# Two chained cross-channel layers: layer 1's row factors loaded last, branches moved within PE's code, a halved last chunk

## What was changed

Five edits. The row factors of layer 1 are sent after the last chunk of x, behind a wait for the chunk two before the end, and not between chunks 7 and 8; DVE makes layer 1's row matrices later to match. Nearly every one of the 26 branches in PE's program stands one or two products v later. One of the four warm-up products of PE is left out. The last fill of rows1 signals after each half, its second half writes to banks 6 and 7, and its add and its store are done in two halves.

```diff
--- before.py
+++ after.py
@@ -43,7 +43,7 @@
 LEFTS = FACTORS + 1
 VALUES = LEFTS * CH + RANK * CH * CH
 DMA = 16
-WARM_UP = 4
+WARM_UP = 3
 
 BLOCK_WORDS = 256
 AHEAD = 2
@@ -63,12 +63,12 @@
 WEIGHTS = tuple((step, batch) for step in ("rows0", "columns0", "columns1", "rows1") for batch in range(BATCHES))
 
 BLOCK_IN = (
-    ("rows0", 1, 3), ("rows0", 2, 6), ("rows0", 4, 5), ("rows0", 6, 1), ("rows0", 8, 0),
-    ("rows0", 9, 7), ("rows0", 11, 3), ("rows0", 13, 3), ("rows0", 14, 6), ("columns0", 1, 2),
-    ("columns1", 1, 2), ("columns1", 3, 1), ("columns1", 5, 1), ("columns1", 7, 0), ("columns0", 11, 2),
-    ("columns0", 13, 1), ("columns0", 15, 1), ("columns1", 15, 3), ("rows1", 1, 7), ("rows1", 3, 7),
-    ("rows1", 5, 7), ("rows1", 7, 7), ("rows1", 9, 7), ("rows1", 11, 6), ("rows1", 13, 6),
-    ("rows1", 15, 6))
+    ("rows0", 1, 4), ("rows0", 3, 0), ("rows0", 4, 6), ("rows0", 6, 2), ("rows0", 8, 1),
+    ("rows0", 9, 7), ("rows0", 11, 4), ("rows0", 13, 4), ("rows0", 15, 0), ("columns0", 1, 3),
+    ("columns1", 1, 3), ("columns1", 3, 3), ("columns1", 5, 2), ("columns1", 7, 1), ("columns1", 9, 0),
+    ("columns0", 13, 2), ("columns0", 15, 2), ("rows1", 0, 1), ("rows1", 2, 1), ("rows1", 4, 0),
+    ("rows1", 6, 0), ("rows1", 8, 0), ("rows1", 10, 0), ("rows1", 12, 0), ("rows1", 14, 0),
+    ("rows1", 15, 7))
 BLOCKS = len(BLOCK_IN)
 
 ACT_SPREADS = {("rows0", 0): 4, ("rows0", 1): 4, ("columns0", 0): 4, ("columns0", 1): 2, ("columns1", 0): 4,
@@ -230,17 +230,22 @@
                 load_x(3)
                 sp.dma_start(F[:, 1].rearrange("q f p k n -> q (f p k n)"), col_factors[1]
                              ).then_inc(factors_loaded[1], DMA)
-                for j in range(4, 8):
+                for j in range(4, CHUNKS):
                     load_x(j)
+                sp.wait_ge(x_loaded[CHUNKS - IN_FLIGHT], DMA)
                 sp.dma_start(RF[:, 1], row_factors[1]).then_inc(row_factors_loaded[1], DMA)
-                for j in range(8, CHUNKS):
-                    load_x(j)
-
-                for j in range(CHUNKS):
+
+                for j in range(CHUNKS - 1):
                     wait_dve_done(sp, ("rows1", j))
                     sp.dma_start(out[j], X[:, CHUNK2 * j:CHUNK2 * (j + 1)].rearrange("q a s c -> q (a s c)")
                                  ).then_inc(stored, DMA)
-                sp.wait_ge(stored, DMA * CHUNKS)
+                for half in range(CHUNK2):
+                    sp.wait_ge(dve_done, len(DVE_FILLS) + half)
+                    size = FLAT // CHUNK2
+                    sp.dma_start(out[CHUNKS - 1, :, size * half:size * (half + 1)],
+                                 X[:, CHUNK2 * (CHUNKS - 1) + half].rearrange("q s c -> q (s c)")
+                                 ).then_inc(stored, DMA)
+                sp.wait_ge(stored, DMA * (CHUNKS + 1))
 
             @block.gpsimd
             def _(pool):
@@ -421,6 +426,14 @@
                         src = rows_of(first)
                     nc.vector.tensor_tensor(dst, src, dst, ALU.add).then_inc(dve_done, 1)
 
+                def add_half(half):
+
+                    dve.wait_ge(full, len(FILL_ORDER) + half)
+                    dst = XH[:, :, CHUNK2 * (FILLS - 1) + half].rearrange("q k s c -> q k (s c)")
+                    first = MAKE_BANK if half else banks_of(("rows1", FILLS - 1))
+                    src = rows_of(first)[:, :, half]
+                    nc.vector.tensor_tensor(dst, src, dst, ALU.add).then_inc(dve_done, 1)
+
                 dve.wait_ge(ident_step, 2)
                 nc.vector.tensor_reduce(delta_rows[:, :], ident[:, :].rearrange("q (h n b) -> q n h b", h=2, n=CH),
                                         AX.XY, ALU.add).then_inc(masks_ready, 1)
@@ -447,12 +460,12 @@
                 spread_columns("columns0", 1)
                 add_diagonal("columns1", 0)
                 spread_rows("rows0", 3)
-                make_rows(1)
                 spread_columns("columns1", 1)
                 add_diagonal("columns0", 1)
                 spread_columns("columns0", 2)
                 spread_columns("columns0", 3)
                 add_diagonal("columns1", 1)
+                make_rows(1)
                 wait_act_done(dve, ("rows0", FILLS - 1))
                 for n in range(FILLS):
                     add("columns0", n)
@@ -468,8 +481,10 @@
                         spread_rows("rows1", 2)
                 spread_rows("rows1", 3)
                 wait_act_done(dve, ("columns1", FILLS - 1))
-                for n in range(FILLS):
+                for n in range(FILLS - 1):
                     add("rows1", n)
+                add_half(0)
+                add_half(1)
 
             @block.tensor
             def _(pe):
@@ -498,13 +513,15 @@
                     for v in range(NEAR):
                         a, c = divmod(v, PAIR)
                         pair = CHUNK2 * n + a
+                        if (step, n, a) == ("rows1", FILLS - 1, 1):
+                            banks = rows_of(MAKE_BANK).rearrange("q b a (s c) -> q b a s c", c=PAIR)
                         for i, j in QUADRANTS:
                             at = slice(HALF * i, HALF * (i + 1))
                             moving = XH[at, j, pair, :, c] if step == "rows0" else Y[at, j, pair, :, c]
                             last = nc.tensor.matmul(banks[HALF * j:HALF * (j + 1), i, a, :, c],
                                                     weights[at, (NEAR * n + v) % BATCH], moving,
                                                     start=True, stop=True)
-                        if v == NEAR - 1:
+                        if v == NEAR - 1 or (step, n, v) == ("rows1", FILLS - 1, NEAR // 2 - 1):
                             last.then_inc(full, 1)
                         after((step, n), v)
 
```

## The program it belongs to

```python
def layer(x, w, qw1, qw2, kw1, kw2, qdd, kdd):      # G = 1, I = 2, M = 16
    b, h, t, s = x.shape
    x = x.reshape(b, 1, h, t, s)
    ret = jnp.einsum('BGMTS,GMN->BGNTS', x, w + jnp.eye(16))
    hq = jnp.einsum('BGMTS,BTGIM->BGITS', x, qw1)
    ret = ret + jnp.einsum('BGITS,BTGIM->BGMTS', hq, qw2)
    hk = jnp.einsum('BGMTS,BSGIM->BGITS', x, kw1)
    ret = ret + jnp.einsum('BGITS,BSGIM->BGMTS', hk, kw2)
    ret = ret + x * qdd.transpose(0, 2, 3, 1)[:, :, :, :, None]
    ret = ret + x * kdd.transpose(0, 2, 3, 1)[:, :, :, None, :]
    return ret.reshape(b, h, t, s)

x = layer(x, *L0)
x = layer(x, *L1)
```

## Where the time went without the edit

| | before |
|---|---|
| median of 3 runs (lowest, highest) | 122.43 us (122.23, 122.92) |
| profiled execution | 121.96 us, span of its slowest core (core 0) 120.2 us |
| spans of cores 0 to 7 | 120.2, 119.1, 115.9, 116.7, 119.3, 117.0, 120.0, 119.7 us |
| mean granted clock of cores 0 to 7 | 0.956, 0.966, 0.990, 0.998, 0.970, 0.980, 0.971, 0.965 |
| busy on core 0 | PE 104.2 us (87%), DVE 72.9, ACT 54.2, POOL 20.2 |
| HBM | 9.63 MB read, 8.39 MB written on core 0 |

### One profiled run, no edit

The page is one execution under the profiler, slowest core; times in us unless marked ns, Lnnn a source line. Parts: engine busy times, 40 slices in busy tenths (PEclk is TensorE's granted clock), DMA queues, the critical chain, the costliest instruction groups (busy, mean ns, idle before and its releaser), DMA issues.

```text
span 120.2 us, 6940 instructions; the slowest of 8 cores (115.9 to 120.2 us)
## 1 busy us (share of the span) xinstructions
PE 104.2 (87%) x3272; PEld 96.8 (81%) x3272; DVE 72.9 (61%) x100; ACT 54.2 (45%) x78; POOL 20.2 (17%) x18
## 2 busy tenths in 40 slices
PE   4995999995950699999999988989999999999930
PEld 2335999993940699999899988989999999999930
DVE  4629044644940297409988979694575766757660
ACT  2209547977771037961588966776910000000000
POOL 2009659096000294000000000000000000000000
PEclk9999999999678559999999999999999999999999
DMA  2996875998676870000000000000017867768674
GB/s 75 211 243 241 237 224 170 303 199 274 188 191 188 300 187 25 5 5 8 5 5 3 5 5 0 5 5 5 5 59 290 322 266 299 286 241 338 248 293 183
DMA packets 5372, 18.47 MB, mean 154 GB/s; under 512 B 608, under 2 KB 736, under 8 KB 5344
## 3 DMA queue, kind: packets, MB, share of 16 engines
q1 hardware_dynamic: 5120, 17.62, 44.6%
q10 hardware_dynamic: 224, 0.41, 1.6%
HBM read 9.63 MB, written 8.39 MB: 150 GB/s over the span
## 4 chain that ended last, share of the span: by engine, by line
PE 59%; DMA 24%; DVE 8%; issue 5%; SPq 0%
PE PS L504 38%; DMA X<-in_x_dram 24%; PE PS L520 18%; DVE W L392 4%; DVE Y L422 3%; PE PS L578 2%; PE PS L565 2%; DVE X L422 1%; SPq L225 0%
## 5 line engine op out<-in xcount | busy, mean ns | idle before, releaser
L504 PE MATMUL PS<-X,W 64*64 64x64 f32 x1024 | 31.3, 292 | 3.1 <-DMA X<-in_x_dram 1.6
L504 PEld LDWEIGHTS PS<-X,W 64*64 64x64 f32 x1024 | 30.1, 161 | 4.4 <-DMA X<-in_x_dram 2.6
L504 PE MATMUL PS<-Y,W 64*64 64x64 f32 x1024 | 30.1, 292 | 0.0
L504 PEld LDWEIGHTS PS<-Y,W 64*64 64x64 f32 x1024 | 30.0, 150 | 0.0
L422 DVE TENSOR_TENSOR X<-PS,X 128x1024 f32<-128x1024 f32 x16 | 19.6, 1225 | 10.8 <-PE PS L504 9.4
L319 ACT ACTIVATE Y<-PS 128x1024 f32<-128x1024 f32 x16 | 16.3, 1022 | 16.6 <-PE PS L504 16.6
L422 DVE TENSOR_TENSOR Y<-PS,Y 128x1024 f32<-128x1024 f32 x16 | 19.1, 1219 | 6.7 <-ACT Y L319 3.6
L392 DVE TENSOR_SCALAR W<-PS,mask 128x256 f32<-128x256 f32 (+1 forms) x32 | 15.3, 544 | 10.2 <-PE PS L565 10.1
L322 ACT ACTIVATE X<-PS 128x1024 f32<-128x1024 f32 x16 | 16.4, 1029 | 9.4 <-PE PS L520 9.4
L520 PE MATMUL PS<-Y,W 64*64 64x128 f32 x512 | 17.2, 271 | 1.2 <-DVE Y L422 1.1
L520 PE MATMUL PS<-X,W 64*64 64x128 f32 x512 | 16.9, 270 | 0.0
(11 more groups left out here) (24 smaller groups left out, 26.9 us busy)
## 6 DMA issues: line engine op xcount, KB each, us to landing
X<-in_x_dram SPq DMA_DIRECT2D x16, 512.0 KB, 5.1
out_dram<-X SPq DMA_DIRECT2D x16, 512.0 KB, 4.0
RF<-in_row_factors_dram SPq DMA_DIRECT2D x1, 288.0 KB, 6.6
F<-in_col_factors_dram ACTq DMA_DIRECT2D x1, 256.0 KB, 7.5
F<-in_col_factors_dram SPq DMA_DIRECT2D x1, 256.0 KB, 5.1
RF<-in_row_factors_dram SPq DMA_DIRECT2D x1, 144.0 KB, 2.7
RF<-in_row_factors_dram ACTq DMA_DIRECT2D x1, 144.0 KB, 3.2
KD<-in_col_diag_dram SPq DMA_DIRECT2D x1, 128.0 KB, 8.8
```

Source lines behind the costliest of these rows:

```text
L504: last = nc.tensor.matmul(banks[HALF * j:HALF * (j + 1), i, a, :, c], weights[at, (NEAR * n + v) % BATCH], moving, start=True, stop=True)
```

## Expected

PE bounds the slowest core from 30 us on, x before. 122.43 - 0.9 gives about 121.5 us with the hole, a further 4.3 less 117.2 without; weighted slightly towards a shorter hole: 121.3 us, range 116.9 to 124.5.

## On the chip

The kernel after takes 145.06 us (median of 4 runs, 141.59 to 148.06). The kernel before took 122.68 us beside it (4 runs, 122.23 to 122.96). All eight cores are slower: their spans are 132.0 to 139.8 us, where before they were 115.9 to 120.2 us.

What follows compares the result with a forecast made beforehand.

Steps and rivals of the forecast that it cites:

- the 5 us hole of PE near 35 us: PE idle 5.20 us at 34.78 us, amid making column matrices; taken for late program code, costing about 4.3 us.
- the branches decide the outcome: Moved branches in PE's program: hole stays, about 121.5 us; hole goes, about 117.2 us, perhaps 1 us less.
- the warm-up product gives nothing: Start of PE's program: the removed product lies ahead of a wait for DVE, so its removal gains nothing.
- if the hole stays, which I hold likeliest: PE's hole at 34.78 us remains despite moved branches; only the end's 0.9 us is gained, about 121.5 us.
- Its way to the other side: Later branches fetch blocks later; a second, equal hole adds 4.3 us on the slowest core, about 125.8 us; slower overall 0.24.
- 0.9 us for the end: Last add and store in halves: 0.57 us less adding after PE's end, 0.3 us from a smaller last store.

## Review

### Why the prediction was wrong

It forecast 121.3 us, in a range of 116.9 to 124.5 us, and gave 0.24 to slower. The measured time is 145.06 us.

- **The main cause.** The change moved the labels in PE's program that the hints name into the last 20 words of the 256-word pieces in which the program is fetched, and the pieces then came too late: on the slowest core a transfer of 16 KB of the program starts within each of the four long stalls, 2.2 to 2.6 us before its end. With the new branch places alone the old kernel took 144.38 us; with the old places put back and every other edit kept, the new one took 122.30 us, as before. Five small products (20 words) put ahead of untouched branches, only to shift the code, gave 150.89 us. With branches and hints in those last words but the labels that they name left at the old places it was 122.19 us. So a label in the last words (a late label) is necessary for the loss. It is not the whole: with late labels and early hints the time was 128.27 us. Only both together give 22 us: then the long stalls don't end after the second one, and the slowest core has 21.3 us of stalls, where it had 5.2 us before.
- **What it got right.** It took the 5 us hole of PE near 35 us for late code, which fits: the hole lies at the first word of a piece, a transfer of 16 KB of the program starts in it 2.3 us before its end, and without branches and hints no stall was over 2.2 us. It said that the branches decide the outcome. It said that the warm-up product gives nothing, and nothing was seen of it: the four other edits together came out at a ratio of 0.9988 (0.9942 to 1.0034).
- **The step that failed: "if the hole stays, which I hold likeliest".** It saw in the branch places only when a block is fetched, and so asked whether one hole would stay, go or be doubled, at 4.3 us each. Its way to the other side was one more hole of the same size, 125.8 us. But the edit moved nearly all labels at once to where a piece can come too late, and there were many holes: PE stalled 7 to 11 times on each core. On the slowest core four of 3.1 to 6.3 us made 16.7 us, and seven of up to 0.9 us the other 4.6 us. It could have been seen that the old branches all stood 22 to 41 words before the end of a piece, by counting words in the program, and that a place one or two values of v later, 16 words each, uses up most of that.
- **A term that was mis-sized: 0.9 us for the end.** It was to come from adding and storing the last chunk in halves. With the old branch places and the halves the last add did end 0.65 us earlier (at 115.97 us, where the whole add ended at 116.62 us). But 4.2 us were then left until the end of the span and not 3.6 us, and both spans were 120.2 us. The term measured about zero. What holds the end is not shown: on that core the store traffic had fallen to 26 GB/s by 118.2 us.
- **A price that was left out: the clock.** The long stalls of the slowest core are followed by a stretch at a lower granted clock. After a stall of 2.4 us, which one late label made, the clock was 0.66 on average over 5 us and PE lost another 1.7 us by an estimate. In the kernel after the clock was 0.50 to 0.84 in the 2 us behind each of the four stalls of 3.1 to 6.3 us on the slowest core, and 1.00 behind those of up to 0.9 us. In that kernel PE is busy 4.4 us longer with the same work.
- **Against having no hints at all.** Without any branch or hint the kernel took 126.59 us. Against that the well placed hints are worth 3 to 4 us, and the badly placed ones cost 18 us more than none.

Open is why late hints and late targets multiply each other (122.19 us with the hints and branches alone late, 128.27 us with the targets alone, 145.06 us with both), and why the later stalls lie at words 237 to 242 of a piece and not at its start. A trace shows when 16 KB of code are fetched, but not which. Nor does the number of pieces tell: in the kernel after, on core 7, the fetches of three pieces had started when the first long stall began (16.98 us) and of four when it ended (23.31 us), but on core 0 of the kernel before as many had started by those times. Nor does one late label always cost a stall: the label moved alone, near the start of the last step, cost 2.4 to 2.7 us on every core, while the same label at the same place cost nothing where all labels were late and the hints early. The place in the piece is thus needed for the loss, but it doesn't tell which pieces stall.

### What to carry to other kernels

Where a program has branch hints, count the instruction words from the last alignment and keep every label that a hint names well inside its 256-word piece: with the branches just ahead of the labels 22 to 41 words before the end the kernel was fast (122.68 us), with all but one of them 5 to 20 words before it was not (145.06 us). An edit that adds or drops an instruction of that engine shifts the labels after it in this program, so the places have to be counted again; 20 words cost 26 us or more here. Before pricing an edit to such places, run the kernel with no hints at all as a yardstick, and put into the range that many pieces come late at once, with the clock that follows the long stalls (0.50 to 0.84 over 2 us here).

### What the runs showed of the hardware that I had not expected

- Hints that stand near the end of a 16 KB piece and name labels near the end of one were worse than none: 145.06 us against 126.59 us.
- The place of the hint and of the never-taken branch did not matter while the label that it names was well placed: 122.19 us with both at words 236 to 251.
- One label near the end of its piece, among others that were not, stalled PE at the start of the piece that holds it, 2.4 to 2.7 us on every one of the eight cores, some 250 words before the code at the label. With all labels there and the hints early, that stall was on no core.
- Without hints the program's pieces come nearly in time: beside the loads of x a crossing cost up to 2.2 us, later at most 0.9 us. With hints in the program single stalls were far longer: up to 8.2 us beside the loads (labels late, hints early), and long after them 2.4 to 2.7 us with one late label and 3.3 to 4.9 us in the last step of the kernel shifted by 20 words. The stalls of the kernel after in its last step, 0.3 to 0.9 us, were no longer than those without hints.
